# DLRM tower with gathered and selected embeddings: GpSimd's gathers of tiles 1 to 15 get waits on TensorE's progress

## The chip, the core and the metric
The kernel runs on one core of a Trainium2 chip. Its engines are TensorE (PE, matrix products and transposes into PSUM), VectorE (DVE), ScalarE (ACT), GpSimd (POOL, which here issues gathers from tables in memory) and SyncE (SP, which here issues plain transfers). They run at the same time and meet at semaphores. The metric is the device time of one execution in microseconds; the median of three runs is compared.

## The reference
2048 samples, 27 embedding tables with rows of 128 numbers, a dense vector of 128 per sample. Cut to what matters:

```python
e = stack([tbl_f[ids[:, f]] for f in range(27)], axis=1)      # 2048 x 27 x 128
x = einsum('bfd,bgd->bfg', e, e)[:, lower triangle]           # 351 pairs
z = concatenate([bottom, x], axis=1)
h = concatenate([z, bottom], axis=1)                          # 607 columns
h = relu(h @ W_top1 + b_top1)                                 # 512
h = relu(h @ W_top2 + b_top2)                                 # 256
y = h @ W_top3                                                # 2048 x 1
```

## The kernel before
The samples are worked in 8 **halves** h of 256, each of two **tiles** of 128 (tile t = 2h is even, t = 2h + 1 odd). Ten small tables are *selected*: they stand in SBUF, split in a high and a low part, and VectorE writes one-hot matrices (`one_hot`) that TensorE multiplies with them (`select`). The other 17 tables are *gathered*: GpSimd issues one indirect transfer for each feature and tile, 128 rows of 512 bytes, 64 KB, into `emb`, which has two slots, one for even and one for odd tiles.

The 17 gathered features form five groups g of 3, 3, 4, 3 and 4. TensorE transposes them group by group (`rows(t, g)`), each once its gathers have landed (`gathered`); with that the group's slot in `emb` is free for tile t + 2, and `filled` counts it. `filled` counts all of TensorE's finished PSUM banks in the order of its program.

TensorE's program in a half h, which sets the order of all: 26 one-hot **steps**, one for each chunk of the tables (8 steps of four tables, 8 of four, 10 of two), with `onehot_used` counting them; after step 16 the rows of the even tile, groups 0 to 3; after step 26 group 4 and the transposed dense vector (`bottom_rows`); layer 2 of half h - 2 (`mlp2`); the gram products of the even tile (`products`, four spans of 8 x 4 samples, `grammed` counts spans); layer 3 of half h - 2; the rows of the odd tile; layer 1 of half h - 1 (`mlp1`); the gram products of the odd tile. Half 0 differs: its tables are taken in pairs or alone as they are split, which makes 50 steps, a group of rows of tile 0 stands behind each of its later sets, and it has no layers. Halves 0 and 1 have no layers 2 and 3, half 0 and half 7 no layer 1; the layers left over come at the end. `OH_AT[h]` is the count of steps ahead of half h.

ScalarE copies selected rows and rows of groups to `embT`, and gram products to `inter`; SyncE stores these to memory (`grams`) and loads them back in another layout (`load_packs`). VectorE has at most five one-hots ahead of TensorE (`RING`).

GpSimd's program is one list: tile by tile, feature by feature, lines 350 to 362. The gathers of tile t are issued during half t // 2 - 1 and after. Before the change the only waits in it are for the ids and, at the first gather of a group from tile 2 on, that `rows(t - 2, g)` is filled. The gathers of tiles 0 and 1 wait for ids alone. After the last gather GpSimd loads four packs of the last half.

Of the kernel before, what the change touches and what calls it, by code (L numbers as in the profile page):

```python
# [34 lines left out]
def dlrm_tower(nc, bottom, ids, sel_ids, gather_tables, select_tables, w_top1, b_top1, w_top2, b_top2, w_top3, out):  # L35
# [20 lines left out]
    for f in range(1, NF):  # L56
        k, g = f * (f - 1) // 2, 0
        while g < f:
            n = min(f - g, P - k % P)
# [10 lines left out]
    NGR = -(-NGA // 4)  # L70
# [5 lines left out]
    for rows in shapes:  # L76
        of_shape = [i for i in range(NSEL) if select_tables[i].shape[0] == rows]
        FOURS += [(of_shape[a:a + 4],) + table_chunks(rows) for a in range(0, len(of_shape), 4)]
    K = FOURS[0][1]
    assert all(k == K for _, k, _ in FOURS) and all(four[-1] - four[0] == len(four) - 1 for four, _, _ in FOURS)  # L80
    CHUNKS = [table_chunks(t.shape[0])[1] for t in select_tables]
    CHUNK_AT = [sum(CHUNKS[:i]) for i in range(NSEL)]

    TWOS = [(four[a:a + 2], k, chunks) for four, k, chunks in FOURS for a in range(0, len(four), 2)]
    TWOS = TWOS[:1] + TWOS[-1:] + TWOS[1:-2] + [([i], k, chunks) for four, k, chunks in TWOS[-2:-1] for i in four]
    TABLE_ORDER = [i for two, _, _ in TWOS for i in two]


    PIECE = BANK // D
    PIECES = [(TABLE_ORDER.index(i), a, min(PIECE, CHUNKS[i] - a)) for two, _, chunks in TWOS for a in range(0, chunks, PIECE) for i in two]  # L90
    SPLIT_BY = [max(p for p, (x, _, _) in enumerate(PIECES) if x == n) + 1 for n in range(NSEL)]
    PIECES_OF = [[p for p, (n, _, _) in enumerate(PIECES) if TABLE_ORDER[n] in two] for two, _, _ in TWOS]
# [3 lines left out]
    OH_AT = [sum(len(one) for one in ONEHOTS[:h]) for h in range(HALVES + 1)]  # L96
    ROW_IDS = sorted({c for _, _, c in FOURS})
    ROW_AT = {c: sum(x for x in ROW_IDS if x < c) for c in ROW_IDS}
    GRAMS = P // QUADS // SPAN
# [64 lines left out]
    with ExitStack() as ctx:  # L164
# [3 lines left out]
        def sem(name):  # L168
            return ctx.enter_context(nc.semaphore(name))
# [74 lines left out]
        onehot_used = sem("onehot_used")  # L244
        filled = sem("filled")
        freed = [sem(f"freed_{b}") for b in range(BANKS)]
        grammed = sem("grammed")
# [15 lines left out]
        def is_filled(eng, *key):  # L263
            eng.wait_ge(filled, fill[key])
# [11 lines left out]
        def load_packs(eng, h, packs, loaded):  # L276

            both = grams[2 * h:2 * h + 2].rearrange("t s f g n -> (t s) f g n")
            for f, g, n, c, k in packs:
                eng.dma_start(packed[k:k + n, c, :].rearrange("k (s n) -> k s n", s=2 * QUADS),  # L280
                              both[:, f, g:g + n, :].rearrange("s k n -> k s n")).then_inc(loaded[c], 16)
# [60 lines left out]
        @block.gpsimd  # L342
        def _(pool):
            for c in ROW_IDS:
                pool.iota(row_id[:, ROW_AT[c]:ROW_AT[c] + c], pattern=[[1, c]], base=0, channel_multiplier=c).then_inc(row_id_ready, 1)
            pool.wait_ge(ident_zeroed, 1)
            pool.affine_select(out=ident[:, :], in_=ident[:, :], compare_op=ALU.not_equal, fill=1.0,
                               base=0, pattern=[[-1, P]], channel_multiplier=1).then_inc(ident_ready, 1)
            pool.wait_ge(ids_loaded[0], 16)
            for t in range(TILES):  # L350
                if t == 2:
                    pool.wait_ge(ids_loaded[1], 16)
                if t == ID_SLOTS:
                    pool.wait_ge(ids_loaded[2], 16)
                for g, features in enumerate(GROUPS):
                    if t >= TILE_SLOTS:
                        is_filled(pool, "rows", t - TILE_SLOTS, g)
                    for f in features:
                        pool.indirect_dma_start(  # L359
                            out=emb[:, t % TILE_SLOTS, f, :], out_offset=None, in_=gather_tables[f],  # L360
                            in_offset=bass.IndirectOffsetOnAxis(ap=ids_all[:, t % ID_SLOTS, f:f + 1].bitcast(U32), axis=0),
                        ).then_inc(gathered[t % TILE_SLOTS][g], 16)
            pool.wait_ge(packed_split, CH * (HALVES - 1))
            pool.wait_ge(stored, 16 * QUADS * TILES)
            load_packs(pool, HALVES - 1, POOL_PACKS, packs_pool)
# [447 lines left out]
```

## Time and profile before

| what | us |
|---|---|
| median of 3 runs | 382.04 |
| lowest, highest run | 380.87, 382.43 |
| span of the profiled execution | 633.3 |
| busy in it: TensorE, GpSimd, VectorE, ScalarE | 402.0, 262.1, 254.0, 144.4 |
| mean granted TensorE clock in it | 0.827 |

The span is the time from the first to the last instruction of the one execution that was profiled. It is 1.66 times the runs' time, so its stretches have to be looked at one by one before a duration is taken. A line of the profile gives start and duration in us, engine, source line (L389 is line 389), operation, what is written and read, and in brackets how long the engine was idle ahead of it and what ended that. "issue" is idle time for which the profile shows no releaser; "remote", or an unknown queue, is a semaphore whose update was not recorded. PEld is TensorE's weight load.

### The profile page before, as it was taken

How to read it: one execution, taken by the hardware profiler on the slowest of the kernel's cores; microseconds unless marked ns; L12 is line 12 of the kernel's file. 1: busy time of each engine (PE TensorE's matmuls, PEld its weight loads, DVE VectorE, ACT ScalarE, POOL GpSimd, SP SyncE). 2: the span in 40 equal slices, each digit the busy share in tenths (PEclk: the TensorE clock that was granted, in tenths of full speed). 3: DMA queues.
4: the chain of work that ended last, by engine and by line, in shares of the span. 5: the costliest groups of instructions: out<-in, count | busy, mean ns of one | idle time of the engine just before them, and what ended most of it. 6: DMA issues, size and time to landing. Idle time of an engine off the chain costs nothing.

```text
span 633.3 us, 10256 instructions
## 1 busy us (share of the span) xinstructions
PE 402.0 (63%) x4321; PEld 374.0 (59%) x4321; DVE 254.0 (40%) x341; ACT 144.4 (23%) x268; POOL 262.1 (41%) x283
## 2 busy tenths in 40 slices
PE   2207655492738928298465956469392892839997
PEld 2206543492727918197464955469381992829986
DVE  3117955191315704074040921338040560407422
ACT  3204722020302213112311123012130221311521
POOL 6761447317370364505463073712646045550010
PEclk9999967597668969599595996769776896959999
DMA  8812652114221232114121241211321132211021
GB/s 200 174 50 77 175 167 77 52 28 135 55 55 40 64 104 65 41 40 128 35 75 28 45 134 47 61 39 36 127 64 53 36 81 84 64 40 39 9 61 9
DMA packets 44889, 45.76 MB, mean 72 GB/s; under 512 B 32720, under 2 KB 35558, under 8 KB 43948
## 3 DMA queue, kind: packets, MB, share of 16 engines
q1 hardware_dynamic: 33646, 26.52, 16.3%
q0 software_dynamic: 8896, 17.89, 10.9%
q10 hardware_dynamic: 2302, 0.70, 0.5%
q8 instruction: 34, 0.56, 0.4%
q14 instruction: 11, 0.09, 0.0%
HBM read 39.52 MB, written 5.55 MB: 71 GB/s over the span
## 4 chain that ended last, share of the span: by engine, by line
PE 50%; issue 20%; another core or an unknown queue 18%; ACT 5%; DVE 4%; DMA 2%; SPq 0%; ACTq 0%; DVEq 0%
PE work L389 21%; PE gram L416 16%; PE work L401 3%; PE work L442 2%; PE work L443 2%; PE work L444 2%; DVE onehot L536 2%; ACT embT L506 2%; ACT embT L675 2%; DMA inter<-in_tbl 1%; PE work L470 1%; DVE tab_lo L521 1%; DMA misc<-in_bottom 1%; PE work L459 1%
## 5 line engine op out<-in xcount | busy, mean ns | idle before, releaser
L359 POOL DMA_INDIRECT emb<-in_tbl,ids_all x272 | 258.2, 949 | 304.9 <-PE work L401 217.7
L536 DVE TENSOR_TENSOR onehot<-ids_bc,row_idf 125x1024 fp32r<-125x1024 int32 (+2 forms) x232 | 199.4, 921 | 94.0 <-PE work L389 60.9
L416 PE MATMUL gram<-embT 128*54 128x52 f32 x2048 | 110.3, 264 | 161.7 <-issue 134.6
L389 PE MATMUL work<-onehot,tab_hi 125*128 125x256 f32 x672 | 172.8, 296 | 51.2 <-DVE onehot L536 26.0
L416 PEld LDWEIGHTS gram<-embT 128*54 128x54 f32 x2048 | 93.9, 179 | 181.5 <-issue 164.2
L389 PE MATMUL work<-onehot,tab_lo 125*128 125x256 f32 x672 | 169.2, 291 | 0.0
L389 PEld LDWEIGHTS work<-onehot,tab_hi 125*128 125x128 f32 x672 | 133.8, 199 | 57.0 <-DVE onehot L536 32.4
L389 PEld LDWEIGHTS work<-onehot,tab_lo 125*128 125x128 f32 x672 | 134.3, 200 | 0.0
L675 ACT COPY embT<-work 128x512 f32<-128x512 f32 (+1 forms) x41 | 30.4, 795 | 163.5 <-PE work L389 98.9
L569 DVE SCALAR_TENSOR_TENSOR x_lo<-work,x_hi 128x512 fp32r<-128x512 f32 x16 | 11.0, 691 | 103.9 <-ACT x_hi L708 72.6
L683 ACT COPY inter<-gram 118x416 f32<-118x416 f32 x64 | 32.3, 506 | 66.5 <-remote 33.6
L506 ACT COPY embT<-work 128x512 f32<-128x512 f32 (+1 forms) x64 | 36.4, 623 | 25.8 <-remote 16.5
L708 ACT ACTIVATE x_hi<-work 128x512 fp32r<-128x512 f32 x14 | 8.4, 597 | 144.7 <-remote 129.9
L442 PE MATMUL work<-x_hi,w_hi 128*128 128x256 f32 (+1 forms) x128 | 36.9, 288 | 0.8 <-DVE x_lo L601 0.8
L606 DVE TENSOR_TENSOR x_lo<-work,x_hi 128x256 fp32r<-128x256 f32 x8 | 3.4, 424 | 84.6 <-ACT x_hi L702 72.8
L443 PE MATMUL work<-x_lo,w_hi 128*128 128x256 f32 (+1 forms) x128 | 36.2, 283 | 0.0
L444 PE MATMUL work<-x_hi,w_lo 128*128 128x256 f32 (+1 forms) x128 | 36.2, 283 | 0.0
L401 PE MATMUL work<-ident,emb 128*128 128x128 f32 x272 | 35.8, 278 | 0.0
L401 PEld LDWEIGHTS work<-ident,emb 128*128 128x128 f32 x272 | 31.1, 145 | 0.9
L506 DVE COPY embT<-work 128x384 f32<-128x384 f32 x16 | 8.9, 559 | 46.1 <-PE work L401 45.0
L442 PEld LDWEIGHTS work<-x_hi,w_hi 128*128 128x128 f32 (+1 forms) x128 | 24.5, 191 | 1.1 <-DVE x_lo L601 1.0
L443 PEld LDWEIGHTS work<-x_lo,w_hi 128*128 128x128 f32 (+1 forms) x128 | 24.5, 192 | 0.0
(56 smaller groups left out, 220.9 us busy)
## 6 DMA issues: line engine op xcount, KB each, us to landing
ids_bc<-in_sel_ids SPq DMA_DIRECT2D x7, 1280.0 KB
grams<-inter SPq DMA_DIRECT2D x64, 84.5 KB
emb<-in_tbl,ids_all POOLq DMA_INDIRECT x272
misc<-in_tbl SPq DMA_DIRECT2D x3, 448.0 KB
inter<-in_tbl SPq DMA_DIRECT2D x3, 448.0 KB
ids_bc<-in_sel_ids SPq DMA_DIRECT2D x4, 256.0 KB, 5.2
misc<-in_bottom SPq DMA_DIRECT2D x8, 128.0 KB
raw_hi<-in_tbl SPq DMA_DIRECT2D x1, 560.0 KB
```

The costliest lines, as they stand in the source:

```text
L359: pool.indirect_dma_start(out=emb[:, t % TILE_SLOTS, f, :], out_offset=None, in_=gather_tables[f], in_offset=bass.IndirectOffsetOnAxis(ap= ...
L389: mm = nc.tensor.matmul(out, part[0:k, CHUNK_AT[f] + c, :], onehot[0:k, at % RING, i * HALF:(i + 1) * HALF], start=(c == 0 and i % 2 == 0 ...
L401: last = nc.tensor.transpose(out[:, j * P:(j + 1) * P], emb[:, t % TILE_SLOTS, f, :], ident[:, :])
L416: last = nc.tensor.matmul(gram[side * SIDE:side * SIDE + TWO * NF, n % 2, q, 0:COLS], two.rearrange("d s f -> d (s f)"), two[:, :, 0:NG], ...
L442: nc.tensor.matmul(out, w1_hi[0:k, c, cols], x_hi[0:k, at, :], start=(n == 0 and m % 2 == 0), stop=False, skip_group_check=True)
L443: nc.tensor.matmul(out, w1_hi[0:k, c, cols], x_lo[0:k, at, :], start=False, stop=False, skip_group_check=True)
L444: last = nc.tensor.matmul(out, w1_lo[0:k, c, cols], x_hi[0:k, at, :], start=False, stop=(n == CH), skip_group_check=True)
L506: copy(embT[:, t % 2, :, f:f + k], bank("rows", t, g)[:, 0:k * P].rearrange("d (f n) -> d n f", n=P)).then_inc(freeing("rows", t, g), 1)
L536: nc.vector.tensor_tensor(onehot[0:k, at % RING, 0:width], ids_bc[0:k, four[0]:four[-1] + 1, :].rearrange("p i n -> p (i n)"), row_idf[0:k ...
L569: nc.vector.scalar_tensor_tensor(out=x_lo[:, at:at + 2, :].rearrange("p m n -> p (m n)"), in0=bank("mlp1", h, b), scalar=0.0, in1=x_hi[:, ...
L675: nc.scalar.copy(embT[:, :, :, f:f + n], bank("select", h, j, b)[:, 0:n * HALF].rearrange("d (f i p) -> d i p f", f=n, p=P)).then_inc(free ...
L683: nc.scalar.copy(inter[0:ROWS, :, u * SPAN:(u + 1) * SPAN], gram[0:ROWS, n % 2, :, 0:COLS].rearrange("f q g -> f g q")).then_inc(extracted, 1)
```

## The change
In front of each gather of tiles 1 to 15, but for the first two or three of a tile (and a few of tile 2 and 3), GpSimd now waits for a count of its own: tile 1 for one-hot step 8 + 2f of half 0, even tiles by `behind_even`, odd tiles by `behind_odd`. The argument h there is t // 2 - 1, the half in which rows(t - 2) are transposed. The waits at the groups' first gathers stay. The gathers, their order and the programs of the other engines are the same.

```diff
--- before.py
+++ after.py
@@ -346,6 +346,31 @@
             pool.wait_ge(ident_zeroed, 1)
             pool.affine_select(out=ident[:, :], in_=ident[:, :], compare_op=ALU.not_equal, fill=1.0,
                                base=0, pattern=[[-1, P]], channel_multiplier=1).then_inc(ident_ready, 1)
+
+            def behind_even(h, n):
+
+                if 3 <= n < 7 and h:
+                    pool.wait_ge(onehot_used, OH_AT[h + 1] - (10 - (2, 5, 7, 10)[n - 3]))
+                elif n == 7 or n in (8, 9) and h < 2:
+                    is_filled(pool, "bottom", h)
+                elif n in (8, 9):
+                    is_filled(pool, "mlp2", h - 2, n - 8)
+                elif 10 <= n < 13:
+                    pool.wait_ge(grammed, 2 * h * GRAMS + (1, 3, 4)[n - 10])
+                elif n == 13:
+                    is_filled(pool, "rows", 2 * h + 1, 1)
+                elif n > 13:
+                    is_filled(pool, "rows", 2 * h + 1, NGR - 1)
+
+            def behind_odd(h, n):
+
+                if n == 2 and h:
+                    is_filled(pool, "mlp1", h - 1, 1)
+                elif n in (3, 4):
+                    pool.wait_ge(grammed, (2 * h + 1) * GRAMS + n - 1)
+                elif n > 4:
+                    pool.wait_ge(onehot_used, OH_AT[h + 1] + (1, 2, 3, 5, 6, 7, 8, 10, 11, 12, 14, 15)[n - 5])
+
             pool.wait_ge(ids_loaded[0], 16)
             for t in range(TILES):
                 if t == 2:
@@ -356,6 +381,10 @@
                     if t >= TILE_SLOTS:
                         is_filled(pool, "rows", t - TILE_SLOTS, g)
                     for f in features:
+                        if t == 1:
+                            pool.wait_ge(onehot_used, 8 + 2 * f)
+                        elif t > 1:
+                            (behind_odd if t % 2 else behind_even)(t // 2 - 1, f)
                         pool.indirect_dma_start(
                             out=emb[:, t % TILE_SLOTS, f, :], out_offset=None, in_=gather_tables[f],
                             in_offset=bass.IndirectOffsetOnAxis(ap=ids_all[:, t % ID_SLOTS, f:f + 1].bitcast(U32), axis=0),
```

On GpSimd, tile 1 in half 0 (`in_tbl_2` to `in_tbl_10` are its first six tables). Before:

```order
L359 DMA emb<-in_tbl_2,ids_all 128x128
L359 DMA emb<-in_tbl_3,ids_all 128x128
L359 DMA emb<-in_tbl_5,ids_all 128x128
L359 DMA emb<-in_tbl_6,ids_all 128x128
L359 DMA emb<-in_tbl_8,ids_all 128x128
L359 DMA emb<-in_tbl_10,ids_all 128x128
```

After:

```order
L388 DMA emb<-in_tbl_2,ids_all 128x128 [waits onehot_used]
L388 DMA emb<-in_tbl_3,ids_all 128x128 [waits onehot_used]
L388 DMA emb<-in_tbl_5,ids_all 128x128 [waits onehot_used]
L388 DMA emb<-in_tbl_6,ids_all 128x128 [waits onehot_used]
L388 DMA emb<-in_tbl_8,ids_all 128x128 [waits onehot_used]
L388 DMA emb<-in_tbl_10,ids_all 128x128 [waits onehot_used]
```

Nothing moves; each of the 17 gathers of tile 1 now waits for `onehot_used`, the first for step 8 and the last for step 40.

On GpSimd, from the odd tile 3 (gathers 3 to 9, `in_tbl_6` to `in_tbl_17`), which are issued late in half 0 and in half 1. Before:

```order
L359 DMA emb<-in_tbl_6,ids_all 128x128 [waits filled]
L359 DMA emb<-in_tbl_8,ids_all 128x128
L359 DMA emb<-in_tbl_10,ids_all 128x128
L359 DMA emb<-in_tbl_13,ids_all 128x128 [waits filled]
L359 DMA emb<-in_tbl_14,ids_all 128x128
L359 DMA emb<-in_tbl_16,ids_all 128x128
L359 DMA emb<-in_tbl_17,ids_all 128x128
```

After:

```order
L388 DMA emb<-in_tbl_6,ids_all 128x128 [waits grammed,filled]
L388 DMA emb<-in_tbl_8,ids_all 128x128 [waits grammed]
L388 DMA emb<-in_tbl_10,ids_all 128x128 [waits onehot_used]
L388 DMA emb<-in_tbl_13,ids_all 128x128 [waits onehot_used,filled]
L388 DMA emb<-in_tbl_14,ids_all 128x128 [waits onehot_used]
L388 DMA emb<-in_tbl_16,ids_all 128x128 [waits onehot_used]
L388 DMA emb<-in_tbl_17,ids_all 128x128 [waits onehot_used]
```

Again nothing moves; gathers 3 and 4 wait for spans of the odd tile's gram products (`grammed`), those from 5 on for one-hot steps of the next half, and where a group begins the old wait for `filled` stands beside the new one.

## Rows read from the trace of the kernel before

**Rows 1.** The page, head and part 1: busy us (share of the span) xinstructions.
```profile
span 633.3 us, 10256 instructions
...
PE 402.0 (63%) x4321; PEld 374.0 (59%) x4321; DVE 254.0 (40%) x341; ACT 144.4 (23%) x268; POOL 262.1 (41%) x283
```

**Rows 2.** The page, part 4: the chain that ended last, shares by engine.
```profile
PE 50%; issue 20%; another core or an unknown queue 18%; ACT 5%; DVE 4%; DMA 2%; SPq 0%; ACTq 0%; DVEq 0%
```

**Rows 3.** The waits: engine line <- releaser: us in total, times, longest.
```profile
POOL emb L359 <- PE work L401: 217.7, 17, 24.5
...
PE gram L416 <- issue: 134.6, 121, 12.9
```

**Rows 4.** Windows: busy (xcount) of PE, PEld, DVE, ACT, POOL; clock, DMA share, GB/s.
```profile
191.00:213.00 22.00, 19.99 (x233) 19.47 (x234) 15.51 (x16) 4.69 (x8) 0.00 (x0) 0.88 0.17 34
213.00:236.00 23.00, 12.18 (x98) 10.93 (x97) 5.00 (x9) 5.04 (x9) 16.08 (x17) 0.80 0.34 105
572.00:605.00 33.00, 32.20 (x377) 31.38 (x372) 21.24 (x27) 12.38 (x25) 0.00 (x0) 1.00 0.15 33
```

**Rows 5.** GpSimd's timeline in half 2: start, duration, [idle before <- releaser].
```profile
213.84 0.94 POOL L359 DMA_INDIRECT emb<-in_tbl,ids_all  x1 [23.30 <-PE work L401]
215.09 0.94 POOL L359 DMA_INDIRECT emb<-in_tbl,ids_all  x1 [0.30 <-issue]
216.34 0.95 POOL L359 DMA_INDIRECT emb<-in_tbl,ids_all  x1 [0.30 <-issue]
...
234.95 0.94 POOL L359 DMA_INDIRECT emb<-in_tbl,ids_all  x1 [0.30 <-issue]
```

**Rows 6.** Line 359, all gathers: duration ns min/median/max.
```profile
L359 POOL DMA_INDIRECT emb<-in_tbl,ids_all x272: 941/947/1585, 2.9 to 563.6; - x136
```

**Rows 7.** The chain of waits in half 7, no gathers: start us, us, what.
```profile
572.31 15.56 PE work L389 x128
587.86 1.50 PE work L401 x13
589.39 5.06 PE work L389 x40
...
595.11 0.12 PE work L459
...
597.97 3.35 PE gram L416 x128
601.32 0.98 PE work L470 x8
602.30 1.93 PE work L401 x17
...
605.36 3.41 PE gram L416 x128
...
609.33 0.12 PE work L442
```

**Rows 8.** TensorE's timeline at its longest wait, in half 0.
```profile
46.62 0.55 PE L389 MATMUL work<-onehot,tab_hi 125*128 125x256 f32 x1 [25.63 <-DVE onehot L536]
```

**Rows 9.** TensorE's timeline, the end of half 0.
```profile
77.43 0.28 PE L389 MATMUL work<-onehot,tab_hi 125*128 125x256 f32 x1
...
77.91 0.49 PE L401 MATMUL work<-ident,emb 128*128 128x128 f32 x3
...
98.42 0.79 PE L416 MATMUL gram<-embT 128*54 128x52 f32 x20 [0.80 <-DVE embT L506]
```

**Rows 10.** GpSimd's timeline: first gather of tile 0, last of tile 1.
```profile
2.89 1.18 POOL L359 DMA_INDIRECT emb<-in_tbl,ids_all  x1 [1.43 <-DMA ids_all<-in_ids]
...
44.43 0.95 POOL L359 DMA_INDIRECT emb<-in_tbl,ids_all  x1 [0.31 <-issue]
```

**Rows 11.** DMA issues: what loads where, xcount, KB each, us to landing.
```profile
raw_lo<-in_W_top SPq DMA_DIRECT2D x2, 256.0 KB, 2.7
```

**Rows 12.** Line 534: VectorE's separate semaphore waits, ns.
```profile
L534 DVEq EVENT_SEMAPHORE  x12: 21/21/21, 19.3 to 544.5; - x12
```

## Prediction

> **What bounds the kernel now.** I read four things in this order: the span against the measured times, the waits, GpSimd's timeline, and the chain of waits in a stretch without gathers. The first thing to see is that the profiled execution is no picture of an ordinary run: it spans 633.3 us [rows 1], while the runs take 382.0 us. Its chain spends 20% of the span on "issue" and 18% on an unknown queue [rows 2]. Taking both away leaves 0.62 x 633.3 = 393 us, near what is measured. So those stretches belong nearly all to the profiled execution, and the working below uses only stretches that are free of them.
>
> Where they sit matters for this change. TensorE's gram matmuls wait 134.6 us for "issue", while GpSimd waits 217.7 us for TensorE [rows 3]. In the stretch without gathers before 213 us TensorE is busy 19.99 of 22 us; in the next 23 us, with 17 gathers, 12.18; in 572 to 605 us, again without gathers, 32.20 of 33 at a granted clock of 1.00 [rows 4]. In the profiled execution gathers in flight hold the other engines up.
>
> GpSimd has a strict cadence: gathers in a row start 1.25 us apart, 0.95 busy and 0.30 between them [rows 5], also where a gather begins a group and carries a wait that is already met (every third or fourth one in that burst). The median gather is 947 ns [rows 6]. So 34 gathers of one half (two tiles) need 34 x 1.251 = **42.5 us**, and all 272 need 340.3 us.
>
> TensorE's half, undisturbed, is read from the last half [rows 7]: one-hot products from 572.31, second group of row products and rows, layer 2 until 597.97, gram products, layer 3, rows of the odd tile, gram products until 605.36 + 3.41 = 608.77. That is 36.5 us. Halves 2 to 6 also hold layer 1 with 48 matmuls at 0.12 us, 5.8 us: **42.2 us**. Half 1 lacks layers 2 (2.9 us, 595.11 to 597.97) and 3 (0.98): 38.3 us. After the last half come 633.3 - 608.8 = 24.5 us.
>
> So the two engines are almost tied. I call H0 the end of half 0, and work it out backwards from the measured time: 382.0 - 24.5 - 36.5 - 5 x 42.2 - 38.3 = 71.7 us. Forwards, the trace has the last gram products of half 0 starting at 98.42 [rows 9]; with 3.4 us for them and without the 25.6 us hole of TensorE at 20 to 46 us [rows 8] that is 76.2 us. Both fit a TensorE that hardly stalls.
> GpSimd's own chain: first gather at 2.9 [rows 10], 340.3 us of gathers, landing 2.7 us (the nearest row, a plain 256 KB load [rows 11]), the last four transposes 0.5, and from there 633.3 - 604.2 = 29.1 us: 375.5 us. TensorE's chain is the later one by **6.5 us**, less whatever the measured time holds beside the span, which no row shows; it could take all of the 6.5. No row has a gather's landing. The Trainium skill (DMA: Bandwidth & Descriptors, Anatomy of one DMA) gives 2.0 us plus bytes over 436 GB/s, which for 64 KB would be 2.2; by it GpSimd's chain has 0.5 us more room. No row here shows it.
>
> **The change part by part.** Nothing is removed or moved; 215 waits are added on GpSimd alone: 17 on tile 1, 10 on tile 2, 14 on each of tiles 4 to 14 that are even (84), 14 on tile 3 and 15 on each odd tile from 5 (90). Behind each waiting gather stand all later gathers and at the very end four pack loads; whoever waits for that is TensorE's rows.
>
> *A wait that is met.* It rides on the gather, and the rows above show the same 1.25 us with and without one: 0. Where two semaphores are awaited (47 gathers more than before) one wait becomes an instruction of its own; the like on VectorE takes 21 ns [rows 12], so 47 x 0.021 = 1.0 us on GpSimd's chain at most, 0 if it passes during the 0.95 us of the gather ahead.
>
> *Tile 1.* Gather f waits for one-hot step 8 + 2f of half 0, the last for step 40 of 50. Now it starts at 44.43 and the tile is issued by 45.4 [rows 10], without a wait. Step 40 ends at 77.5 in the trace (sixth of the single-table steps that end at 77.9 [rows 9]). From there to the end of half 0 are 101.8 - 77.5 = 24.3 us. Taken off H0 that puts step 40 at 47.4; taking the 25.6 us hole off the trace puts it at 51.9. The last gather of tile 1 then ends at 48.6 or at 53.1: GpSimd's chain starts **3.2 to 7.7 us later**. I take 3.2, since H0 from the measured time contains no profiler. The earlier ones don't bind harder: step 18, after which 12 gathers (15 us) remain, ends some 18 us before step 40.
>
> *All later tiles.* With 48.6 as the start of tile 2, tile 3 is issued by 91.1 and landed by 93.8; TensorE wants its last group at 71.7 + 27.6 = 99.3 (offset 31.5 in a half: 602.30 and 13 of 17 transposes; less 3.9 without layers 2 and 3). Tile 4 starts at 91.1, when its rows (71.7 + 15.6) are already free; its gather 3 at 94.9 waits for step 18, done at 89.7. Tile 5 runs from 112.4 to 133.6; half 2 starts at 110.0, so its gather 5 at 118.6 waits for step 1 (111.0) and its gather 16 at 132.4 for step 15 (124.6). The waits are met 5 to 8 us before GpSimd reaches them, and this grows by 0.3 us a half. In short: from half 1 on GpSimd is back to back before and after the change, and the waits pace nothing. What is late next would be TensorE's rows of tile 15: wanted at 110.0 + 5 x 42.2 + 31.5 = 352.5, landed at 133.6 + 5 x 42.5 + 2.7 = 348.8. With 1.0 us for the double waits, 2.7 us are left.
>
> *Sum.* 382.0 + max(0, 3.2 + 1.0 - 6.5) = **382.0 us**. In the profiled execution's own terms nothing else is left to add: its 633.3 us hold some 250 us that the runs don't have.
>
> **The rivals.**
> *Slower, GpSimd's chain ends last.* If the measured time holds several us beside the span, or a gather's landing is longer than 2.7 us, the room of 6.5 us is gone and tile 1's delay shows in full. The point is that delay plus double waits exceed the room. Price: 3.2 + 1.0 = 4.2 us with no room at all (386), 7.7 + 1.0 = 8.7 as the far end (391), 1 to 4 in between. For it: 42.5 against 42.2 us is a tie, and a TensorE that waits for nothing is seldom so exact. Against it: the backward H0 fits the forward one without it.
> *Faster, gathers hold the others up in ordinary runs too.* The profile shows this plainly [rows 4], and if a part of it remains without the profiler, a gather whose start is tied to a step might hurt less than one in a row of 34, above all in half 0, where tile 1 now runs beside table splitting. The floor is GpSimd's chain, which the change cannot shorten: 375.5. A middle gain is 3 us, 379. Against it: from half 1 on the cadence stays what it was, so only half 0 differs.
> *A gather is cheaper without the profiler.* At 0.95 us instead of 1.25 the waits would bind and really spread the gathers. Then GpSimd has 10 us of room per half, the last gather of an odd tile is released at step 15 (offset 14.6) and wanted at 30, so TensorE does not notice: 382 again, with the gain above a little likelier.
>
> **How the numbers follow.** No measurable change, with its two forms: 0.50, at 382.0, own range 380.5 to 383.9. GpSimd last: 0.28, at 385. Held up less: 0.22, at 379. A measurement of this kernel can tell about 0.5% (1.9 us) from none, so these are also the chances of same, slower and faster. The range leaves out the far end of each rival: 377.0 to 387.0.
>
> **What would show it.** Right: GpSimd's first gathers of tile 1 wait for TensorE's one-hot products, and where the others are undisturbed its gathers stay 1.25 us apart; the last half without gathers keeps 36.5 us and the tail 24.5. A cadence above 1.27 us at gathers with a wait would show that waits do cost (215 x 0.05 = 11 us), and the slower side. The span of the profiled execution may move by tens of us either way, since it is there that gathers hold up the rest; that says little of the runs. The prediction is wrong if the runs move by over 1.9 us: down, if ordinary runs have the stalls too; up, if GpSimd's chain was the last one already.

## The result and the profile after

The changed kernel takes 384.14 us (median of 10 runs, 382.78 to 385.45), the kernel before 382.24 us (380.87 to 383.41, 10 runs). The medians differ by 1.9 us. The ratio of the two sets of runs, which isn't formed from the medians, is 1.0057, 95% interval 1.0036 to 1.0078: **slower by 2.2 us**, small but clear. The time lies in the stated range, but the forecast was no change.

The profiled execution of the changed kernel spans 383.1 us for 384.95 us measured, so only 1.8 us lie beside the span. The page, head and part 1, which answers to [rows 1]; its chain by engine, which answers to [rows 2]:

```profile
span 383.1 us, 10310 instructions
...
PE 342.9 (90%) x4321; PEld 330.8 (86%) x4321; DVE 252.8 (66%) x341; ACT 142.7 (37%) x268; POOL 262.9 (69%) x283
...
PE 79%; DMA 6%; DVE 6%; issue 3%; POOL 2%; ACT 2%; SPq 1%; POOLq 0%
```

The 38% of "issue" and unknown queue of [rows 2] are down to 3%. That is not the change's doing. A second profiled execution of the very kernel before (experiment 1) has the same clean look:

```profile
span 380.8 us, 10256 instructions
...
PE 344.3 (90%) x4321; PEld 332.4 (87%) x4321; DVE 252.8 (66%) x341; ACT 142.8 (37%) x268; POOL 262.7 (69%) x283
```

So the 633.3 us of [rows 1] belong to one disturbed recording of the kernel before; every row of it that has to do with stalls beside gathers, [rows 3], [rows 4] and [rows 8] above all, describes that recording and no run; what disturbed it is open. From here on the kernel before is read from experiment 1 (span 380.8 us). Two windows of it, with the columns of [rows 4]:

```profile
191.00:213.00 22.00, 22.00 (x285) 21.81 (x284) 18.79 (x21) 5.32 (x9) 16.52 (x19) 1.00 0.34 83
213.00:236.00 23.00, 22.98 (x343) 22.32 (x340) 13.17 (x19) 11.52 (x25) 17.52 (x19) 1.00 0.46 137
```

With 19 gathers in each window TensorE is busy all of the time at the full clock, where [rows 4] had 12.18 of 23 us. Nor is it slower at its work beside gathers: the 128 one-hot products of a half take 15.55 us in the middle of the run (shown at experiment 1), with gathers under way, and took 15.56 us in the half without gathers of [rows 7]; the even tile's gram products take 3.35 us in both.

Where do the 2.2 us go? TensorE's waits for gathers in the changed kernel (group of the waits: us in total, times, longest); the kernel before has no such line:

```profile
PE work L430 <- DMA emb<-in_tbl,ids_all: 2.0, 2, 1.2
```

The chain of waits in half 7 (start us, us, what) shows one of the two, after the last gathers of tile 15:

```profile
346.74 0.94 POOL emb L388
347.99 0.95 POOL emb L388
349.25 0.94 POOL emb L388
350.49 2.89 DMA emb<-in_tbl,ids_all
353.43 0.67 PE work L430 x4
```

The last gather starts at 350.49, its data have landed 2.89 us later, and only then do the last four transposes of tile 15 start; TensorE's own row says that it had waited 1.17 us. The other wait is for tile 13, 0.80 us at 311.0. Together 2.0 us, of the 2.3 us by which the two spans differ. In the kernel before TensorE's timeline has all 17 transposes in one piece, and GpSimd's last gather started at 345.20:

```profile
353.43 0.66 PE L430 MATMUL work<-ident,emb 128*128 128x128 f32 x4 [1.17 <-DMA emb<-in_tbl,ids_all]
```

```profile
349.71 2.05 PE L401 MATMUL work<-ident,emb 128*128 128x128 f32 x17
352.82 0.37 PE L416 MATMUL gram<-embT 128*54 128x52 f32 x7 [1.05 <-ACT embT L506]
```

```profile
345.20 0.95 POOL L359 DMA_INDIRECT emb<-in_tbl,ids_all  x1 [0.31 <-issue]
```

With 2.0 us from the gather's end to its landing, tile 15 was there at 348.1 and its last group wanted at 349.71 + 13/17 of 2.05, less pipelining, 351.2. That is the room that GpSimd's chain had: **3.1 us**. In the changed kernel the last gather ends at 351.44, 5.3 us later; 5.3 less 3.1 is 2.2, beside the 2.0 us of waits in the trace.

The delay is made in half 0. GpSimd's timeline there (the bracket is the idle time ahead and who ended it; 0.30 is the cadence and no wait), changed kernel:

```profile
33.92 0.94 POOL L388 DMA_INDIRECT emb<-in_tbl,ids_all  x1 [2.24 <-PE work L418]
35.62 0.94 POOL L388 DMA_INDIRECT emb<-in_tbl,ids_all  x1 [0.76 <-PE work L418]
37.72 0.94 POOL L388 DMA_INDIRECT emb<-in_tbl,ids_all  x1 [1.16 <-PE work L418]
...
41.45 0.94 POOL L388 DMA_INDIRECT emb<-in_tbl,ids_all  x1 [1.54 <-PE work L418]
...
45.13 0.94 POOL L388 DMA_INDIRECT emb<-in_tbl,ids_all  x1 [1.49 <-PE work L418]
...
50.13 0.95 POOL L388 DMA_INDIRECT emb<-in_tbl,ids_all  x1 [0.30 <-PE work L418]
51.38 0.95 POOL L388 DMA_INDIRECT emb<-in_tbl,ids_all  x1 [0.30 <-issue]
...
66.29 0.95 POOL L388 DMA_INDIRECT emb<-in_tbl,ids_all  x1 [1.45 <-PE gram L445]
```

In tile 1 the gathers 6, 7, 8, 10 and 12 come 5.7 us late in sum, so tile 2 starts at 51.38, and in tile 2 the gather that waits for a gram span comes another 1.15 us late, and two of the gathers behind it take 0.9 us longer together. Before, the same place reads [rows 10] and, in experiment 1, tile 2 right behind tile 1 at 45.73:

```profile
44.48 0.95 POOL L359 DMA_INDIRECT emb<-in_tbl,ids_all  x1 [0.30 <-issue]
45.73 0.94 POOL L359 DMA_INDIRECT emb<-in_tbl,ids_all  x1 [0.30 <-issue]
```

The kernel before has its own idle time later, when GpSimd has caught up with TensorE's rows: 1.67 us ahead of tile 4.

```profile
91.30 0.94 POOL L359 DMA_INDIRECT emb<-in_tbl,ids_all  x1 [1.67 <-PE work L401]
```

1.4 us of that are beyond the cadence. The changed kernel comes too late to have that wait, or the shorter losses that the kernel before has in tiles 2 and 3. So of 5.7 + 2 us some 2.4 are given back and 5.3 remain.

### The profile page after: what moved, and what is told of

The parts are those of the page before. It is cut to its first block, busy times and chain, and to the rows that moved or that the text cites. A ratio compares the mean times of both kernels' runs of the same rounds, so it can differ in the third digit from the quotient of the medians.

```text
span 383.1 us, 10310 instructions
## 1 busy us (share of the span) xinstructions
PE 342.9 (90%) x4321; PEld 330.8 (86%) x4321; DVE 252.8 (66%) x341; ACT 142.7 (37%) x268; POOL 262.9 (69%) x283
## 4 chain that ended last, share of the span: by engine, by line
PE 79%; DMA 6%; DVE 6%; issue 3%; POOL 2%; ACT 2%; SPq 1%; POOLq 0%
PE work L418 39%; PE gram L445 13%; PE work L430 7%; PE work L471 4%; PE work L472 4%; PE work L473 4%; DMA raw_lo<-in_tbl 4%; DVE onehot L565 3%; POOL emb L388 2%; DVE tab_lo L550 2%; PE work L488 2%; PE work L490 2%; PE work L489 2%; DMA emb<-in_tbl,ids_all 2%; PE work L499 1%
## 5 line engine op out<-in xcount | busy, mean ns | idle before, releaser
L418 PE MATMUL work<-onehot,tab_hi 125*128 125x256 f32 x672 | 170.5, 293 | 24.1 <-ACT tab_hi L676 13.1
L418 PE MATMUL work<-onehot,tab_lo 125*128 125x256 f32 x672 | 166.6, 287 | 0.2 <-issue 0.2
L418 PEld LDWEIGHTS work<-onehot,tab_hi 125*128 125x128 f32 x672 | 131.3, 195 | 31.0 <-issue 16.6
L418 PEld LDWEIGHTS work<-onehot,tab_lo 125*128 125x128 f32 x672 | 131.8, 196 | 0.0
L445 PEld LDWEIGHTS gram<-embT 128*54 128x54 f32 x2048 | 55.4, 134 | 10.2 <-issue 7.6
L445 PE MATMUL gram<-embT 128*54 128x52 f32 x2048 | 57.5, 218 | 7.5 <-issue 4.1
L473 PEld LDWEIGHTS work<-x_hi,w_lo 128*128 128x128 f32 (+1 forms) x128 | 24.5, 191 | 0.0
L488 PE MATMUL work<-x_hi,w_hi 128*128 128x256 f32 x64 | 18.7, 293 | 0.0
```

The costliest lines, as they stand in the source:

```text
L418: mm = nc.tensor.matmul(out, part[0:k, CHUNK_AT[f] + c, :], onehot[0:k, at % RING, i * HALF:(i + 1) * HALF], start=(c == 0 and i % 2 == 0 ...
L445: last = nc.tensor.matmul(gram[side * SIDE:side * SIDE + TWO * NF, n % 2, q, 0:COLS], two.rearrange("d s f -> d (s f)"), two[:, :, 0:NG], ...
L473: last = nc.tensor.matmul(out, w1_lo[0:k, c, cols], x_hi[0:k, at, :], start=False, stop=(n == CH), skip_group_check=True)
L488: nc.tensor.matmul(out, w2_hi[:, c, cols], x_hi[:, at, :], start=(c == 0), stop=False)
```

## The experiments

The theory after the first look is called **chain**: the waits put GpSimd's chain back once, in half 0, and what exceeds the room at the end shows. The rival is that the waits, or the pacing, cost time all along the run.

Times are compared with runs of the kernel before on the same chip. The column "end of tile 15" is the end of GpSimd's last gather in each profile, counted from TensorE's start of half 1, so that the scatter of half 0 (71.4 to 73.6 us over these profiles, also for programs that are the same there) drops out; "TensorE waits" is the sum of its waits for gathers.

| run | end of tile 15, less start of half 1 | later than before | TensorE waits | ratio (95%) |
|---|---|---|---|---|
| 1 kernel before | 272.5 | 0 | 0 | 0.9997 (0.998 to 1.0015) |
| the change | 278.1 | 5.5 | 2.0 | 1.0057 (1.0036 to 1.0078) |
| 2 no waits on tile 1 | 277.7 | 5.2 | 2.0 | 1.0072 (1.0042 to 1.0101) |
| 3 waits on tile 1 only | 276.3 | 3.8 | 1.2 | 1.0047 (1.0026 to 1.0067) |
| 4 tile 1's waits 8 steps later | 281.2 | 8.7 | 5.1 | 1.0185 (1.0157 to 1.0213) |
| 5 waits from tile 3 on | 272.7 | 0.1 | 0 | 0.9997 (0.9977 to 1.0017) |
| 6 idle work, 12 | 273.9 | 1.4 | 0 | 0.999 (0.9971 to 1.0008) |
| 7 idle work, 48 | 278.6 | 6.1 | 3.2 | 1.0124 (1.009 to 1.0158) |
| 8 tile 0 held back | 277.7 | 5.2 | 2.1 | 1.002 (1.0001 to 1.0038) |
| 9 the change, 14 gathers fewer | 261.8 | - | 0 | 1.0007 (0.9986 to 1.0027) |
| 10 kernel before, 14 gathers fewer | 260.8 | - | 0 | 1.0013 (0.9991 to 1.0036) |
| 11 idle work ahead of tile 0 | 272.2 | -0.4 | 0 | 0.9989 (0.9969 to 1.0009) |

**Experiment 1, the kernel before once more**, unchanged. 

> The kernel of before, unchanged, with a profile of its own. Late-start theory (tile 1's waits make GpSimd's chain of gathers start 5.7 us later, and that chain then ends last): this run shows GpSimd issuing tile 1 by 45.4 us, tile 15 landed some 4 to 6 us sooner than in the changed kernel (353.4 us), TensorE's last halves without a wait for gathers, 382.2 us. Rival (the waits themselves or the pacing cost time all along the run): halves 1 to 5 shorter here than the changed kernel's 41.0 us. Also open: whether the profiled execution's span of 633 us comes back (a property of this kernel under the profiler) or not (chance).


Measured: 381.93 us. Tile 1 issued by 45.4 us, no wait of TensorE for a gather. TensorE's half in the middle of the run, chain of waits, kernel before and changed kernel:

```profile
196.80 15.55 PE work L389 x128
...
222.46 3.35 PE gram L416 x128
225.81 0.98 PE work L470 x8
...
234.47 3.35 PE gram L416 x128
237.82 2.23 PE work L389 x17
```

```profile
196.72 15.55 PE work L418 x128
...
222.38 3.35 PE gram L445 x128
225.73 0.98 PE work L499 x8
...
234.37 3.35 PE gram L445 x128
237.72 2.35 PE work L418 x18
```

From the first row to the last these are 41.02 and 41.00 us. While no gather is late the waits cost TensorE nothing: against the rival. The span of 633 us did not come back, neither here nor in any other run.

**Experiment 2, tile 1 without waits**:
```diff
-                        if t == 1:
-                            pool.wait_ge(onehot_used, 8 + 2 * f)
-                        elif t > 1:
+                        if t > 1:
```


> The changed kernel without the 17 waits of tile 1; the 198 of tiles 2 to 15 stay. Late start: 382.2 us, as before (ratio 1.000). Rival (cost of the waits on all tiles): 384 us, since 198 of 215 waits are still there (ratio 1.005).


Measured: 384.32 us, ratio 1.0072. My expectation (382.2) was wrong, and the rival's 384 us is what came; experiment 5 is what decides between them. GpSimd's timeline tells why: tile 1 is on time again, but now tile 2's gathers wait, for the dense vector's transposes (gather 7) and for spans of the gram products (gathers 10 and 11):

```profile
56.34 1.33 POOL L386 DMA_INDIRECT emb<-in_tbl,ids_all  x1 [2.40 <-PE work L452]
...
62.28 0.94 POOL L386 DMA_INDIRECT emb<-in_tbl,ids_all  x1 [2.12 <-PE gram L443]
64.76 0.94 POOL L386 DMA_INDIRECT emb<-in_tbl,ids_all  x1 [1.54 <-PE gram L443]
```

These are 2.1, 1.8 and 1.2 us beyond the cadence, and 1.1 us more where a gather itself took longer: nearly the same delay at the end, 5.2 for 5.5 us. The two parts of the change do not add: whichever comes first ties GpSimd to TensorE in half 0, and the other is then nearly met. TensorE waits for gathers as in the full change:

```profile
PE work L428 <- DMA emb<-in_tbl,ids_all: 2.0, 2, 1.1
```

**Experiment 3, tile 1's waits alone** (the branch for t > 1 taken out). 

> The kernel before with the 17 waits of tile 1 alone. Late start: 383 to 384 us; of the 8 us by which the chain of gathers is later, 5.7 are tile 1's and about 2 the waits of tile 2, so a little less than the full change (ratio 1.002 to 1.005). Rival: 382.2 us (ratio 1.000).


Measured: 383.55 us, ratio 1.0047, as the chain theory has it. Without tile 2's waits 3.8 us of delay remain, and TensorE waits 1.2 us.

**Experiment 4, the cause enlarged**:
```diff
-                            pool.wait_ge(onehot_used, 8 + 2 * f)
+                            pool.wait_ge(onehot_used, 16 + 2 * f)
```


> The changed kernel with tile 1's gathers waiting for step 16 + 2f instead of 8 + 2f, so the last one for step 48 of 50, which ends about 4 us later. Late start: GpSimd's chain is the last one already, so nearly all of it shows: 384.1 + 3 to 4 = 387 to 388 us (ratio 1.014). Rival (number of waits): the same 215 waits, 384 us (ratio 1.005).


Measured: 388.47 us, ratio 1.0185, a little above the 387 to 388 that I expected. The same number of waits, 4.3 us more than the change: the number is not what costs. TensorE now waits three times, in sum

```profile
PE work L430 <- DMA emb<-in_tbl,ids_all: 5.1, 3, 2.2
```

The profile of this run spans 386.5 us, 5.7 above experiment 1's; 0.6 us of that are no wait for gathers. The runs are further above the kernel before, 6.4 us by the medians and 7.1 by the ratio. Of the difference 0.5 us lie in the execution that experiment 1's profile shows: it took 382.61 us, and the median of the kernel before is 382.07. That leaves 0.1 us by the medians and 0.8 by the ratio without a line.

**Experiment 5, waits from tile 3 on**:
```diff
-                        if t == 1:
-                            pool.wait_ge(onehot_used, 8 + 2 * f)
-                        elif t > 1:
+                        if t > 2:
```


> The changed kernel without the waits of tiles 1 and 2 (27); the 188 of tiles 3 to 15 stay. Chain theory (either tile 1's or tile 2's waits tie GpSimd to TensorE in half 0 and put its whole chain some 6 us back, of which 3.3 us are hidden; later waits are always met): 382.1 us, ratio 1.000, tile 15 issued by 346 to 347 us. Rival (waits cost on every tile): 383.8 us, ratio 1.004.


Measured: 381.9 us, ratio 0.9997. 188 of the 215 waits are there and cost nothing; with experiment 2, the 27 of tiles 1 and 2 are the whole effect.

**Experiments 6 and 7, lateness without any wait on TensorE**: ahead of tile 2
```diff
+                    for n in range(12):        # 48 in experiment 7
+                        if n:
+                            pool.wait_ge(idled, n)
+                        pool.memset(idle[:, :], 0.0).then_inc(idled, 1)
```


> The kernel of before without any new wait on TensorE; ahead of tile 2 GpSimd writes a scratch tile 12 times, one after the other, an estimated 2 to 3 us of work that nobody needs. Chain theory: GpSimd's chain has 3.3 us of room at the end, so 382.1 us or up to 0.3 above (ratio 1.000 to 1.001). Rival (it is the tie to TensorE's steps and not the lateness that costs): 382.1 too; this run measures the near side of the room.


Measured: 381.76 us, ratio 0.999. The idle work is 2.2 us; 1.4 reach the end of tile 15 and vanish in the room.

> The same with 48 writes, an estimated 8 to 12 us. Chain theory: all beyond the 3.3 us of room shows, less the 2 to 3 us for which GpSimd sits idle in tiles 2 to 4 of the kernel before: delay of tile 15's end less 3.3, so +3 to +7 us, 385 to 389 us (ratio 1.008 to 1.018). Rival (only waits on TensorE cost): 382.1 us, ratio 1.000.


Measured: 387.36 us, ratio 1.0124. GpSimd's timeline has the inserted work, and the waits are there as in the changed kernel:

```profile
44.43 0.94 POOL L364 DMA_INDIRECT emb<-in_tbl,ids_all  x1 [0.30 <-issue]
45.37 7.72 POOL L356 MEMSET idle<- 128x8 f32 x48
53.72 0.95 POOL L364 DMA_INDIRECT emb<-in_tbl,ids_all  x1 [0.62 <-issue]
```

```profile
PE work L406 <- DMA emb<-in_tbl,ids_all: 3.2, 3, 1.8
```

So lateness alone, with the program's waits as before, does what the change does. The waits are 3.2 of the 4.7 us by which this span (385.5 us) exceeds experiment 1's. The rest is TensorE's clock. Behind the late gathers the last gram products of half 7 take 4.99 us, in every other profile 3.41, and the granted clock (third column from the end) goes down to the lower of its two levels, 1.2 GHz:

```profile
356.00 4.99 PE gram L421 x128
```

```profile
354.30:356.00 1.70, 0.65 (x5) 0.44 (x5) 0.00 (x0) 0.65 (x1) 0.00 (x0) 1.00 0.00 0
356.00:357.50 1.50, 1.50 (x37) 1.50 (x39) 0.00 (x0) 0.00 (x0) 0.00 (x0) 0.59 0.00 0
357.50:359.00 1.50, 1.50 (x38) 1.50 (x36) 0.00 (x0) 0.51 (x1) 0.00 (x0) 0.50 0.05 11
```

Ahead of that TensorE was idle for 1.19 us (for the gather) and 1.05 us (for ScalarE), with 0.66 us of transposes between. The changed kernel idles 1.17 and 1.05 us at the same place and keeps the full clock, so what tips it is not shown. A wait for a late gather can thus cost more than its length. Four of the five runs took 387.3 to 387.5 us and one 385.64, as if it had been spared (mean granted clock 0.987 for that one, 0.975 to 0.979 for the four); no trace of it was kept.

Over all runs the delay less TensorE's waits is 2.6 to 3.6 us where there are waits, and the runs without waits have delays up to 1.4: the room of 3.1 us.

**Experiment 8, GpSimd later from the very start**: one more wait ahead of the first gather.
```diff
             pool.wait_ge(ids_loaded[0], 16)
+            pool.wait_ge(ids_bc_first[0], 16)
```


> The kernel of before; GpSimd's first gather also waits until the first one-hot ids have landed, 3.5 us later than now (6.5 instead of 3.0 us), so that the first tables load with less beside them. If the table loads at the start (until 20 us at about 200 GB/s) are slowed by tile 0's gathers: half 0 ends 0.5 to 2 us sooner, and with GpSimd's room of 3.3 us used up the time is 380.5 to 382 us. If they are not: 382.1 to 382.5 us.


Measured: 382.97 us, ratio 1.002 (1.0001 to 1.0038), outside both of my ranges. The first gather starts at 7.50 us, 4.5 later than in experiment 1. TensorE waits 2.1 us for gathers, as much as in experiment 2, but the time is only 0.8 us above. The table's 5.2 us are in part its yardstick's: half 1 starts at 71.69 us here, 1.9 sooner than in experiment 1, while GpSimd's last gather ends at 349.42, only 3.3 us later than the 346.15 of experiment 1. Of these the room of 3.1 us leaves 0.2, and the spans, 381.2 and 380.8 us, differ by 0.4. Here GpSimd's chain ends last and had not waited for TensorE on its way through half 0, so an earlier half 0 only makes TensorE wait longer. The twelve runs fit that: they lie within 1.0 us (382.33 to 383.32), those of the kernel before on this chip within 3.5 (380.51 to 384.0).

The earlier half 1 doesn't come from quicker loads either. TensorE's first table product starts at 12.83 us here and at 12.42 in experiment 1. From there TensorE's own pace differs, in experiment 1 (L389) and here (L390):

```profile
18.88 0.41 PE L389 MATMUL work<-onehot,tab_lo 125*128 125x256 f32 x1
19.09 0.41 PE L389 MATMUL work<-onehot,tab_hi 125*128 125x256 f32 x1
```

```profile
18.88 0.28 PE L390 MATMUL work<-onehot,tab_hi 125*128 125x256 f32 x1
19.00 0.28 PE L390 MATMUL work<-onehot,tab_lo 125*128 125x256 f32 x1
```

They follow each other at 0.21 and at 0.12 us, though both profiles give the granted clock as 1.00 there. By the fifth wait for a table's low part experiment 1 is 1.8 us behind (36.12 for 34.32 us). Why the pace differs is open.

**Experiment 9, the change with 14 gathers left out**; the same edit on the kernel before is experiment 10:
```diff
-                    for f in features:
+                    for f in features[:-1] if t > 1 and g == NGR - 1 else features:
```
TensorE's wait for the last group counts one gather less from tile 2 on. 

> The changed kernel with all its waits, but tiles 2 to 15 leave out the gather of the last feature (14 gathers; the rows of tiles 0 and 1 stay in their place and are used again, so the output is not the reference's). GpSimd's chain is 14 x 1.25 = 17.5 us shorter. Chain theory: with that much room the change costs nothing: 382.0 us, ratio 1.000, TensorE waits for no gather. Rival (waits or contention cost beside the chain): 383.5 us or more, ratio 1.004.


Measured: 382.12 us, ratio 1.0007 (0.9986 to 1.0027), no wait of TensorE for a gather. With room the whole change, late start and all its waits, costs nothing that can be measured.

**Experiment 10.** 

> The kernel of before with the same 14 gathers left out. Chain theory: it isn't GpSimd that bounds the kernel before, so 382.0 us, ratio 1.000. If fewer gathers also relieve the memory or the other engines: 380 to 381.5 us, and e9 then has to be compared with this run.


Measured: 382.22 us, ratio 1.0013 (0.9991 to 1.0036). 17.5 us less of GpSimd's work leave the kernel before where it is: TensorE's chain bounds it, and fewer gathers relieve nothing else that can be measured. Only 14 of 272 gathers are gone, so by itself this says little on the rival that gathers hold the others up in ordinary runs; against that rival stand the equal 15.55 and 15.56 us of one-hot products with and without gathers.

**Experiment 11, a somewhat later start inside the room**: 12 of the scratch writes ahead of tile 0. 

> The kernel of before with 12 serial scratch writes ahead of GpSimd's first gather: its chain starts about 2.2 us later, inside the 3.3 us of room, while the first tables load with less beside them. If that shortens half 0 as it did in the run held back by 4.5 us (71.7 instead of 73.6 us): 0.5 to 1.5 us faster than before, 380.6 to 381.6 us (ratio 0.996 to 0.999). If the 1.9 us there was scatter of the loads: 382.1 us.


Measured: 381.76 us, ratio 0.9989 (0.9969 to 1.0009). The first gather starts at 4.73 us, 1.7 later than in experiment 1, and the wait ahead of tile 4 shrinks in return (0.43 us for 1.67): the last gather ends at 345.33 us, no later than before. The time is not to be told from no change; a gain of up to 1 us is neither shown nor excluded. No version here is clearly faster than the kernel before.

## Why the prediction was wrong, step by step

*What bounds.* Right in kind: TensorE's chain is last and GpSimd's just behind it, back to back at a cadence of 1.25 us. "393 us, near what is measured" was sound too, since the stalls were the recording's. TensorE's half was 41.0 and not 42.2 us: the undisturbed half I read was the last one, which has 1.05 us of waiting for ScalarE ahead of its last gram products (bracket of the row at 352.82) that layer 1 covers in the others.

*The room.* This term failed by half: 6.5 us stated, 3.1 measured. 1.8 us were what the measured time holds beside the span; I named that but gave it no value in the sum. The rest is mostly time that GpSimd loses against its cadence in tiles 2 to 4 (3.3 us in experiment 1, of which 1.4 are the wait ahead of tile 4): I took its chain as back to back from the first gather, though by my own offsets tile 4 would start (87.9 us) just as its rows come free (87.3). A landing 2.0 us after the gather's end instead of 2.7 works the other way; counted from the gather's start it takes 2.9 us, more than the 2.2 that the prediction quotes beside the sum. In the prediction's own terms the last data land at 345.9 us and are wanted at 352.4; experiment 1 has 348.1 and 351.2.

This is the step that decided. With the measured delay of 5.5 us and a room of 6.5 the sum still says no change; with my delay of 3.2 + 1.0 and the measured room of 3.1 it says 1.1 us slower. The two terms below set the size.

*Tile 1.* 3.2 us taken, 5.7 measured, inside the 3.2 to 7.7 that I gave. "The earlier ones don't bind harder" was checked for step 18 alone; in the trace gathers 6 to 12, for steps 20 to 32, are those that wait.

*Tile 2.* This step was missing, which puts it at nothing. "All later tiles" began at tile 3. Tile 2's gathers from 7 on wait for the dense vector, the gram products and the rows of half 0, which come late because half 0 is long. Beside tile 1's waits it adds 1.1 us of waiting, and it alone is enough for the loss (experiment 2).

*Met waits.* Right: 188 waits at no cost (experiment 5), and the cadence stays 1.25 us. The 47 double waits do become instructions of their own, of 17 ns each in the trace, but of the 1.0 us that I allowed for them nothing shows: with 46 of them experiment 5 ends tile 15 only 0.1 us later.

*The sum.* With the measured terms it reads 382.2 + max(0, 5.5 - 3.1) = 384.6 us; 384.1 was measured. That the time fell inside the range of 377.0 to 387.0 is owed to the range's width; the forecast of no change was wrong. The rival "GpSimd's chain ends last" had the mechanism and the point from which it decides; its price of 1 to 4 us was right too. I gave it 0.28, because a tie of two chains was weighed as a margin.

*The rival of held-up engines* stood on the disturbed recording alone and falls with experiment 1: TensorE is busy for 22.00 of 22 us beside 19 gathers, at the pace it has without them.

## What to carry to other kernels

When two engines' chains end within 1% of each other, each wait that is added to the shorter one has to be followed from its first use in the prologue, where the pace is not that of the steady state; a delay made there stays to the end if the engine is busy back to back. Put a number on the room before saying that a delay is hidden, and count against it the idle time that the engine already has. And if a recording is far longer than the runs, take a second one before reading anything off its stalls.

## What the runs showed of the hardware

GpSimd's cadence of gathers is the same 1.25 us in the disturbed recording and in all others, beside VectorE at 18.79 of 22 us busy and with or without a met wait. I had thought that the profiler might be part of it. The runs speak against that: at 0.95 us a gather, an estimate from its busy time, the chain of 272 would be some 80 us shorter, and the 7.72 us of idle work in experiment 7 could not have made the runs 5.3 us longer. From the start of a 64 KB gather of 128 rows to its landing are 2.9 to 3.0 us, 2.0 after GpSimd is done with it. A serial chain of tiny writes on GpSimd, each waiting for the one before, costs 0.16 us a piece (48 in 7.72 us). And in experiment 7 the granted clock fell from 1.00 to 0.50 right behind two idle stretches of TensorE, of 1.19 and 1.05 us, which made the next 128 gram products 1.58 us longer.
